# Start of the kernel, nine transposes and the last half steps of attention rearranged in a fused transformer layer

**Trace summary.** One profiled execution on the slowest core, in us unless ns is written; L12 is line 12 of the kernel. 1 busy time (PEld: TensorE's weight loads), 2 busy tenths in 40 slices (PEclk: granted clock), 3 DMA queues, 4 the chain that ended last, 5 costly groups with the idle time before them and its releaser, 6 DMA issues.

```text
span 791.6 us, 13358 instructions; the slowest of 8 cores (787.9 to 791.6 us)
## 1 busy us (share of the span) xinstructions
PE 766.8 (97%) x4354; PEld 366.6 (46%) x4354; DVE 329.7 (42%) x633; ACT 336.0 (42%) x849; POOL 214.6 (27%) x395
## 2 busy tenths in 40 slices
PE   7989999999999996899999999999999999999996
PEld 1445555555555553444444444444444444444442
DVE  3466656666666667145235410044400154200333
ACT  4388777766767776422320043401134200334110
POOL 8044876666666666340000000000000000000000
PEclk8999999999999999999999999999999999999998
DMA  9999796588666569978922210011200013100021
GB/s 161 167 163 182 123 146 109 108 129 137 113 116 119 97 107 242 265 129 223 280 88 83 77 54 1 1 53 55 82 24 1 1 56 104 55 0 1 27 80 53
DMA packets 28722, 79.40 MB, mean 100 GB/s; under 512 B 3440, under 2 KB 3568, under 8 KB 27504
## 3 DMA queue, kind: packets, MB, share of 16 engines
q0 software_dynamic: 14688, 28.84, 26.9%
q1 hardware_dynamic: 13968, 49.71, 20.4%
HBM read 90.60 MB, written 30.41 MB: 153 GB/s over the span
## 4 chain that ended last, share of the span: by engine, by line
PE 93%; DVE 2%; ACT 2%; issue 2%; DMA 1%; DVEq 0%; SPq 0%; ACTq 0%
PE b_ps L400 41%; PE sc_ps L400 30%; PE av_ps L400 9%; PE tr_ps L400 7%; PE tr_ps L563 3%; DMA xring<-xt 1%; ACT pex L811 1%; PE tr_ps L417 1%; DVE nm L916 0%; DVE pts L883 0%; DVE bns L960 0%; ACT qT L825 0%; ACT L811 0%; DVE x1T L992 0%; ACT x1bf L786 0%
## 5 line engine op out<-in xcount | busy, mean ns | idle before, releaser
L400 PE MATMUL sc_ps<-x1T,w1r 128*128 128x512 bf16 x768 | 168.7, 379 | 0.0
L806 ACT ACTIVATE hT<-sc_ps,cst_sb 128x512 bf16<-128x512 f32 x128 | 87.8, 687 | 175.8 <-PE sc_ps L400 175.8
L357 POOL TENSOR_SCALAR pex<-pex,rr 128x256 bf16<-128x256 bf16 x256 | 118.1, 475 | 120.3 <-DVE rr L895 120.0
L400 PE MATMUL b_ps<-xT,wqkvT 128*128 128x512 bf16 x512 | 123.3, 384 | 3.5 <-DVE xT L866 3.5
L811 ACT ACTIVATE pex<-sc_ps,nm 128x256 bf16<-128x256 f32 x256 | 118.0, 485 | 15.3 <-DVE nm L916 14.0
L400 PEld LDWEIGHTS sc_ps<-x1T,w1r 128*128 128x128 bf16 x768 | 74.7, 98 | 89.5 <-issue 0.5
L400 PE MATMUL b_ps<-w2sb,hT 128*128 128x512 bf16 x512 | 111.8, 379 | 0.0
L1018 DVE SCALAR_TENSOR_TENSOR xres<-bbc,p,xres 128x1024 f32<-128x1024 f32 x16 | 20.5, 1279 | 154.9 <-ACT xres L855 154.9
L916 DVE TENSOR_REDUCE nm<-sc_ps 128x4 f32<-128x1024 f32 x64 | 74.9, 1212 | 11.2 <-PE sc_ps L400 11.2
L400 PEld LDWEIGHTS b_ps<-w2sb,hT 128*128 128x128 bf16 x512 | 50.2, 98 | 60.3
L400 PEld LDWEIGHTS b_ps<-xT,wqkvT 128*128 128x128 bf16 x512 | 48.9, 99 | 55.1 <-issue 8.0
(11 more groups left out here) (109 smaller groups left out, 638.5 us busy)
## 6 DMA issues: line engine op xcount, KB each, us to landing
w1img<-w POOLq DMA_DIRECT2D x32, 256.0 KB, 5.6
xres<-z1d SPq DMA_DIRECT2D x16, 512.0 KB, 3.9
out<-xres SPq DMA_DIRECT2D x32, 256.0 KB, 2.4
w1r<-w1img SPq DMA_DIRECT2D x3, 2048.0 KB, 22.6
xring<-x SPq DMA_DIRECT2D x10, 512.0 KB, 6.5
z1d<-xring SPq DMA_DIRECT2D x10, 512.0 KB, 5.3
w2img<-w POOLq DMA_DIRECT2D x20, 256.0 KB, 5.1
w2sb<-w2img SPq DMA_DIRECT2D x5, 1024.0 KB, 13.0
```

The source lines that it names most:

```text
L357: k = e.tensor_scalar(q, q, rr[:, (u % 2) * 4 + j:(u % 2) * 4 + j + 1], 1.0, ALU.mult, ALU.mult)
L400: return e.matmul(out, lhsT, rhs, start=start, stop=stop, skip_group_check=True)
L806: e.activation(hT[:, f * 512:f * 512 + 512], sc_ps[:, (n % 4) * 512:(n % 4) * 512 + 512], AF.Gelu, bias=cst[:, f:f + 1], scale=1.0).then_i ...
```

**Starting point.**

| what | before |
|---|---|
| median of 3 runs | 793.08 us (792.8 to 793.97) |
| the profiled execution, its own time | 793.18 us |
| span of the profiled core | 791.6 us |
| TensorE busy | 766.8 us, 97% |
| VectorE, ScalarE, GpSimd busy | 42%, 42%, 27% |
| TensorE busy from 0 to 30 us | 24.2 us |
| TensorE busy from 30 to 300 us | 264.8 us |
| TensorE busy from 300 to 340 us | 32.7 us |
| granted clock from 15 to 21 us | 0.50 |
| chain that ended last | 93% TensorE |

**Computes.**

```python
# x: (8, 2048, 1024); 16 heads of 64; 8 chunks of 256 tokens; softmax inside a chunk
q, k, v = split(x @ Wqkv.T)
lam = sigmoid(relu(log(pos + 1) @ Wl1.T + bl1) @ Wl2.T + bl2)      # per head and token
scores = (q @ k.T) * 64 ** -0.5 * lam                               # per chunk and head, lam along the keys
a = softmax(scores) @ v
x1 = layernorm(x + a @ Wout.T + bout)
h = gelu(x1 @ W1[7] + b1[7])
y = (h @ W2[7] + b2[7]) * softmax(x1 @ Wr.T)[:, 7]
out = layernorm(x1 + y)
```

**Patch.**

- Start: the second x chunk is loaded from ScalarE's queue instead of SyncE's; the load of the output bias moves from step 5 to step 7; TensorE runs 14 zeros instead of 8 ahead of the first q, none later, and begins q with the first x chunk alone. VectorE splits lambda before it casts the router weights. ScalarE touches Exp once after the first lambda copy.
- Half steps: 68 instead of 70; scores and all that follows them run two half steps behind q and k instead of four. The output units move by two (the last ones by one to four).
- x1 tiles 0 to 8 are transposed by DMA from SyncE's queue instead of by TensorE and VectorE; tiles 9 and 10 stay in half steps 66 and 67.
- Last half steps: the transposes of half step 64 come before the scores, the output unit of 66 before its transposes, the first four FFN units come in 66 and 67, and the first block of `W1` has a place that is free earlier and is loaded first.

```diff
 NT = 16
-HS = 70
+HS = 68
...
     "h_mm", "gelu", "y_mm", "z2", "rt_mm", "rt_sb", "rtt_mm", "rsm", "rex", "p7", "nmr",
-    "x1id", "xb2", "bn2", "mv2", "lnv2", "rs2", "nrm2",
+    "x1t0", "x1t1", "x1id", "xb2", "bn2", "mv2", "lnv2", "rs2", "nrm2",
 ) + tuple(f"wq{j}" for j in range(8)) + tuple(f"wk{j}" for j in range(8)) \
...
-WO_HS = [23 + 2 * w for w in range(16)] + [57, 59, 61, 63, 64, 65, 66, 67]
+WO_HS = [21 + 2 * w for w in range(16)] + [53, 57, 59, 61, 63, 64, 65, 66]
 WO_BY_HS = {i: w for w, i in enumerate(WO_HS)}
...
 Z1_STEP = {(i + 1) // 2: t for t, i in enumerate(LN1_HS[:11])}
-X1_BY_HS = {i + 2: t for t, i in enumerate(LN1_HS[:11])}
+X1_DMA = 9
+X1_STEP = {(i + 1) // 2 + 1: t for t, i in enumerate(LN1_HS[:X1_DMA])}
+X1_BY_HS = {66: 9, 67: 10}
...
     g, odd = divmod(i, 2)
-    if i >= 6:
-        TR_USERS.append(("t", i - 6))
+    if i >= 4:
+        TR_USERS.append(("t", i - 4))
     if not odd:
...
+    W1_PLACE = (2, 0, 1)
     def w1_at(f, cc):
...
             return w1f[:, cc * 1024 + f8 * 128:cc * 1024 + f8 * 128 + 128]
-        o = fb * 8192 + cc * 1024 + f8 * 128
+        o = W1_PLACE[fb] * 8192 + cc * 1024 + f8 * 128
         return w1r[:, o:o + 128]
...
         e.dma_start(lc[:, :], lc_d.ap()).then_inc(sem["lc"], 16)
-        for n in range(2):
-            e.dma_start(xring[:, n * 1024:n * 1024 + 1024],
-                        bass.AP(xt_d, n * 1024, [[4096, 128], [1, 1024]])).then_inc(sem[f"xs{n}"], 16)
+        xs_load(e, 0)
         e.dma_start(sel[:, :], sel_d.ap()).then_inc(sem["c_sel"], 16)
...
         for step in range(36):
+            if step == 31:
+                e.wait_ge(sem["b6_mm"], B6_AT[("v", 31)])
+                w1_load(e, 0)
             if step == 5:
                 e.wait_ge(sem["x0c"], 2)
-                e.dma_start(bbc[:, :], bass.AP(bout_d, 0, [[0, 128], [1, 1024]])).then_inc(sem["bout_in"], 16)
             if 5 <= step < 11:
                 e.wait_ge(sem["b7_out"], B7_AT[("k", step)])
+                if step == 7:
+                    e.dma_start(bbc[:, :], bass.AP(bout_d, 0, [[0, 128], [1, 1024]])).then_inc(sem["bout_in"], 16)
                 xa_load(e, step - 5)
...
                 z1_store(e, Z1_STEP[step])
+            if step in X1_STEP:
+                x1_dma(e, X1_STEP[step])
             if step - 3 in Z1_STEP and Z1_STEP[step - 3] + 6 < NT:
...
             if step == 31:
-                e.wait_ge(sem["b6_mm"], B6_AT[("v", 31)])
                 e.wait_ge(sem["b7_mm"], B7_AT[("k", 31)])
-                for fb in range(3):
-                    e.wait_ge(sem[f"w1img{fb}"], 128)
-                    e.dma_start(w1r[:, fb * 8192:fb * 8192 + 8192],
-                                bass.AP(w1img_d, fb * 8192, [[32768, 128], [1, 8192]])).then_inc(sem[f"w1_in{fb}"], 16)
+                w1_load(e, 1)
+                w1_load(e, 2)
         for t in range(11, 14):
...
+    def xs_load(e, n):
+        e.dma_start(xring[:, n * 1024:n * 1024 + 1024],
+                    bass.AP(xt_d, n * 1024, [[4096, 128], [1, 1024]])).then_inc(sem[f"xs{n}"], 16)
+    def x1_dma(e, t):
+        s, tt = divmod(t, 4)
+        e.wait_ge(sem["nrm"], t + 1)
+        e.dma_start_transpose(ap(x1T, 16384, 128, 0, s * 4096 + tt * 128, (512, 8), (1, 128)),
+                              x1bf[:, (t % 2) * 1024:(t % 2) * 1024 + 1024]).then_inc(sem[f"x1t{t % 2}"], 16)
+    def w1_load(e, fb):
+        e.wait_ge(sem[f"w1img{fb}"], 128)
+        e.dma_start(w1r[:, W1_PLACE[fb] * 8192:W1_PLACE[fb] * 8192 + 8192],
+                    bass.AP(w1img_d, fb * 8192, [[32768, 128], [1, 8192]])).then_inc(sem[f"w1_in{fb}"], 16)
     def z1_store(e, t):
...
             g, odd = divmod(i, 2)
-            u = i - 4
+            u = i - 2
...
                 add_bout(e, (i - 17) // 4)
-        for t in range(14, 16):
+        for t in range(13, 16):
             add_bout(e, t)
...
             lam_unit(0)
-            zeros(8)
+            zeros(14)
             e.wait_ge(sem["wq0"], 16)
+            e.wait_ge(sem["x0c"], 1)
+            q(0, 1)
+            lam_unit(1)
+            lam_unit(2)
             e.wait_ge(sem["x0c"], 2)
-            q(0, 1, 2, 3)
-            lam_unit(1)
-            zeros(2)
+            q(2, 3)
             xt_ready(0, 2)
             q(4, 5)
-            lam_unit(2)
-            zeros(2)
+            lam_unit(3)
             e.wait_ge(sem["wk0"], 16)
             k(0, 1, 2, 3, 4, 5)
-            lam_unit(3)
             xt_ready(0, 3)
...
             if f == 0:
-                e.wait_ge(sem["tr_out"], TR_AT[("x1", 4 * gi + 3)])
+                if gi == 0:
+                    e.wait_ge(sem["x1t0"], 16 * ((X1_DMA + 1) // 2))
+                    e.wait_ge(sem["x1t1"], 16 * (X1_DMA // 2))
+                if gi >= 2:
+                    e.wait_ge(sem["tr_out"], TR_AT[("x1", 4 * gi + 3)])
             for cc in range(8):
...
             g, odd = divmod(i, 2)
-            u = i - 4
+            u = i - 2
+            if i == 64:
+                p_transpose(u - 2)
             if 0 <= u < NU and not odd:
...
                     v_unit(g + 1)
-            if not first and 0 <= u - 2 < NU:
+            if i == 66:
+                wo_unit(WO_BY_HS[i])
+            if not first and 0 <= u - 2 < NU and i != 64:
                 p_transpose(u - 2)
...
                 k_unit(g)
-            if i in WO_BY_HS:
+            if i in WO_BY_HS and i != 66:
                 wo_unit(WO_BY_HS[i])
+            if i == 67:
+                h_unit(0, 1)
             if 0 <= u - 2 < NU and (u - 2) % 2:
...
+            if i == 66:
+                h_unit(0, 0)
             if i == 67:
-                h_unit(0, 0)
-            if i == 68:
-                h_unit(0, 1)
                 h_unit(0, 2)
-            if i == 69:
                 h_unit(0, 3)
...
     def scalar_program(e):
+        xs_load(e, 1)
         e.wait_ge(sem["pos"], 1)
...
         e.copy(lams[:, 0:512], av_ps[:, :]).then_inc(sem["l0_out"], 1)
+        e.activation(lnt[:, 2:3], posb[:, 4:5], AF.Exp).then_inc(sem["ln_set"], 1)
+        e.wait_ge(sem["ln_set"], 2)
         for i in range(HS):
             g, odd = divmod(i, 2)
-            u = i - 4
-            if i in LN1_BY_HS:
+            u = i - 2
+            if i in LN1_BY_HS and i != 65:
                 rstd_rows(e, LN1_BY_HS[i])
...
                 av_out(e, (u - 2) // 2)
+            if i == 65:
+                rstd_rows(e, LN1_BY_HS[i])
             if i in LN1_BY_HS:
                 ln1_act(e, LN1_BY_HS[i])
-            if i == 68:
-                gelu(e, 0)
-                gelu(e, 1)
-            if i == 69:
-                gelu(e, 2)
-                gelu(e, 3)
+            if i == 67:
+                for n in range(4):
+                    gelu(e, n)
         for gi in range(4):
...
         e.wait_ge(sem["nmr"], t + 1)
-        if t >= 2:
+        if 2 <= t < X1_DMA + 2:
+            e.wait_ge(sem[f"x1t{t % 2}"], 16 * (t // 2))
+        elif t >= 2:
             e.wait_ge(sem["tr_mm"], TR_AT[("x1", t - 2)])
...
             e.tensor_copy(xT[:, n * 1024:n * 1024 + 1024], xring[:, n * 1024:n * 1024 + 1024]).then_inc(sem["x0c"], 1)
+        e.wait_ge(sem["lam0"], 1)
+        lam_split(e, 0)
         e.wait_ge(sem["lc"], 16)
...
         e.memset(lsc[:, :], 0.0).then_inc(sem["lam0"], 1)
-        e.wait_ge(sem["lam0"], 2)
-        lam_split(e, 0)
         for i in range(HS):
             g, odd = divmod(i, 2)
-            u = i - 4
+            u = i - 2
+            if i == 64:
+                pt_out(e, u - 2)
             if 0 <= u < NU and not odd:
...
                 row_max(e, u + 1)
-            if 0 <= u - 2 < NU:
-                v = u - 2
-                e.wait_ge(sem["tr_mm"], TR_AT[("t", v)])
-                if v >= 2:
-                    e.wait_ge(sem["av_mm"], v // 2)
-                e.tensor_copy(pts[:, (v % 2) * 1024:(v % 2) * 1024 + 1024], tr_ps[:, :]).then_inc(sem["tr_out"], 1)
+            if 0 <= u - 2 < NU and i != 64:
+                pt_out(e, u - 2)
             if not odd:
...
             ln2_tile(e, t)
+    def pt_out(e, v):
+        e.wait_ge(sem["tr_mm"], TR_AT[("t", v)])
+        if v >= 2:
+            e.wait_ge(sem["av_mm"], v // 2)
+        e.tensor_copy(pts[:, (v % 2) * 1024:(v % 2) * 1024 + 1024], tr_ps[:, :]).then_inc(sem["tr_out"], 1)
...
```

**Forecast.** The prediction took TensorE as the bound in nearly all of attention: 793.1 - 5.5 (start) - 4.0 (transposes) - 4.0 (end of attention) = 779.6 us, given as 780 us, range 774 to 788.

**Effect.** Change in run time: -1.7%.

The changed kernel takes 780.36 us (780.0 to 780.85, 4 runs) beside 793.53 us of the kernel before on the same chip: a ratio of 0.9832, 95% interval 0.9817 to 0.9848, or 13.2 us less. The span of its profiled, slowest core falls from 791.6 to 778.5 us; TensorE's busy time, by the page, from 766.8 to 751.4 us (the page after lacks some TensorE records, so that difference is too large). The experiments were timed later, each beside the kernel before, and their ratios are compared.

A forecast was written before the change was run, and what follows sets the result against it.

The forecast's parts named there:

- Transposes: Middle of attention: nine x1 transposes leave TensorE, 0.45 us each, 4.0 us in all, with no stall expected from DMA.
- End of attention: After the projections: about half of 8.6 us of TensorE idle time and slow products goes, 4 us.
- Start: First 30 us: TensorE's wait for the second x cast and the reduced clock after it mostly go, counted as 5.5 us.
- The strongest way to slower: x1 tiles: slow DMA transposes make ScalarE wait 2 us at each of nine, about 797 us; slower by over 0.2%: 0.07.

**Why the prediction was right, and where a step of it missed.**

The time was within half a microsecond of the forecast, 780.4 us against 780, but as a sum in which one term was too large and two too small. That the errors cancelled is luck.

Two marks of TensorE's timeline are used here: the product with sel, which ends the start of the kernel (at 24.77 us before, on the slowest core), and the first product of the feed-forward part's second half, called y (at 397.64 us before). From y to the end the profiled cores take 393.8 to 394.2 us, before and after. The main cause is work and waits that TensorE no longer has between these marks: 10.96 of the 13.02 us that the slowest core gained by the first y product. Putting the nine x1 transposes back on TensorE lengthened that stretch from 361.9 to 367.4 us (the kernel's ratio to before rose from 0.983 to 0.990), and putting the scores back to four half steps behind q and k lengthened it to 365.6 us (ratio 0.986). Start, transposes and lag, each put back alone, cost 2.7 + 5.5 + 3.7 = 11.9 us of 13.0 by these marks, each on one core; by the ratios, 3.5 + 5 + 2.1, some 10.6 of 13.2 us.

- **Transposes, forecast at 4.0 us.** The mechanism was right: 0.45 us of TensorE for each of nine tiles, all on the path, and no stall from DMA, whose transposes landed in 3.1 to 7.4 us with two buffers. The term was mis-sized: it measured 5.5 us. With the transposes on TensorE, VectorE's copy of x1 stands ahead of the copy of the probabilities; where no output unit filled the gap, TensorE waited 1.2 us for it.
- **End of attention, forecast at 4.0 us.** Right as to the mechanism: the waits for VectorE's copies where no projections are left. The waits for VectorE from 285 to 345 us fell from 8.4 to 4.2 us on the slowest cores. Of the 10.96 us, some 5.5 are left to this term once the transposes are taken off. The step two half steps ahead is worth 3.7 us of that on one core, 2.5 on another, 2.1 in the ratio. Without it, a pair of row maxima, 2.33 us on VectorE, falls behind the last k product, TensorE waits 3.5 us for the copy behind them, and on the first of these cores then runs at reduced clock (0.77 and 0.89 in the next two windows of 5 us). In the kernel before, eight products after a gap took 3.17 us instead of 1.89 there on the slowest core, 1.3 us more, and cores without that slow stretch (0 to 3) were 1.6 us faster from sel to y. The reordered last half steps and the earlier first block of `W1` were not run alone, so their share stays open.
- **Start, forecast at 5.5 us: the step that failed.** It was to lose the wait for x and the low clock after it, and be held back only by weights that TensorE overtakes. On four of eight cores that came true: they began the product with sel at 18.4 to 19.1 us, and waited 2.3 us for weights in all (on core 0). On the other four it began at 22.3 to 22.7 us, only 2.1 us earlier than on the slowest core before, and the slowest core is the time. There the second x load, now in a queue of its own, slowed the small table `lc` of lambda's weights from 1.9 us (from issue to landing) to 6.5 to 7.3 us, TensorE waited up to 3.7 us for it, and the granted clock fell as before, to a mean of 0.74 from 10 to 20 us (0.62 before). The forecast took the slowest core's gap away without asking what else would be late once the loads ran side by side. With the whole start put back alone the kernel lost 3.5 us in its ratio, whose interval reaches from 1.8 to 5.4 us; on four cores of one execution the first y product came 1.4 to 5.3 us later, 2.7 on the core used in the sum above. So 5.5 us is at the edge of what was measured, and the step is wrong in its mechanism more surely than in its size. Which of the start's other parts (zeros, order of products, lambda's split, early Exp) carries that was not run apart.

That the late table was the work of the second x load, and that the wait moves, was shown by two kernels. With the x load held back until the table had landed, lambda's first product came by 6.4 us on every core, but TensorE then waited 1.5 to 3.0 us for x and nothing was gained (ratio 0.9865). With twelve zeros moved ahead of the wait, two cores that began q 0.52 us apart ended the first part 5.3 us apart, one of them at half clock. In the changed kernel itself both count: beside core 0, core 6 begins lambda's first product 2.35 us later, for want of the table, loses 2.18 us more up to the first q, as its products run at half clock, and regains 0.93 us up to sel, while core 0 waits for weights.

The Trainium skill, "DMA: Bandwidth & Descriptors", section "Queues, rings and completion order", says that each DMA engine serves in turn the queues that have work, a packet at a time. By that rule a load in a second queue takes turns with the table in the first instead of standing behind it; the trace agrees, with 1.7 to 2.0 us for the table on the eight cores before and 4.4 to 7.3 us after.

The Trainium skill, "TensorE: Matmul & The Clock Gate", section "Part 1: The HAM clock gate (the "warmup" mystery)", says that the array's resting state is 1.2 GHz, half of its 2.4 GHz, and that activity releases it. The trace agrees as to the two levels: 0.50 from 15 to 21 us before, 1.00 once the first part is over.

The strongest way to slower, slow DMA transposes that make ScalarE wait at each tile, did not happen: a transpose was in place at most 7.4 us after its issue, and its buffer was needed again only two tiles, eight half steps, later. Its price was added up wrongly: nine waits of 2 us on top of the forecast 779.6 us give 797.6, but that keeps the start's gain of 5.5 us, which the same sentence took away.

**What to carry to other kernels.**

A gain at the start counts only on the core that is last: look at the spans of all cores before and after, and ask what a load in a new queue will make late, the small tables first. Moving work off the bound engine is worth its own time plus the waits that its helpers, here VectorE's copies, put into places without filler. At the end of a pipeline, the stage that still has other work to stand behind decides: one pair of blocks further ahead was worth 2 to 4 us here with the same instructions.

**What the runs showed of the hardware that was not expected.**

- A table of 44 KB that landed 1.7 to 2.0 us after its issue needed 4.4 to 7.3 us once a 512 KB load started beside it from another queue; with that load held back it landed in 1.8 to 2.2 us again.
- The same program, with its first q product started at 11.84 and 11.32 us on two cores, needed 12.34 and 7.59 us for the same products. The slower core had waited 2.03 us before them and ran them at a granted clock of 0.50, the other had waited 0.92 us and ran at 1.00. Elsewhere waits of 2.31 and 3.49 us were followed by no fall.
- A DMA transpose of 128 x 1024 bf16 from SBUF to SBUF landed in 3.1 to 4.6 us at the median of a core's nine, 7.4 at most, and no wait of TensorE or of ScalarE for it is in the trace.
- The profile's row of the granted clock can miss a fall: after a wait of 3.14 us two products took 1.86 us, as at half clock elsewhere, where the row reads 1.00.
